# Three edits to a transformer-block kernel: waits behind attention, the order of the prologue, one tanh per attention step

## The diff under test

- Attention: one tanh per step over banks 0 to 3, with one semaphore step per attention step in both directions, in place of two tanhs over two banks each.
- Prologue: ScalarE norms the rows of chunks 2 and 3; TensorE turns the normed rows of the next chunk between two products of this one; the bias is added by a one-row product into the projection's bank, and GpSimd's four additions are gone; only the heads of the first key group are turned ahead of attention, the others in the steps of the first unit, as are the sums of the values and the tails; the heads of the second chunk are turned over five steps; VectorE's order follows.
- Behind attention: the store of the normed rows of the last chunk goes from SyncE's queue to ScalarE's; the sizes for the decay (`lam`) and their exp are computed among the shared expert's work and not ahead of the routing; the placing of the last chunk stands one piece of the shared expert earlier.

```diff
@@ gpsimd
-                pool.wait_ge(bo_loaded, 16)
-                for c in range(NC):
-                    pool.wait_ge(xna_ready, c + 1)
-                    xc = X[:, CT * c:CT * (c + 1), :]
-                    pool.tensor_tensor(xc, xc, bo[:].unsqueeze(1).to_broadcast([P, CT, C]), ALU.add).then_inc(bias_added, 1)
@@ tensor, prologue (turn_normed is the body that stood in the loop)
+                turn_normed(0)
+                for c in range(NC):
                     pe.wait_ge(xnaT_ready, c + 1)
...
                     for r in range(CT):
+                        if c and r == CT // 2 and c + 1 < NC:
+                            turn_normed(c + 1)
...
+                    if c == 0:
+                        turn_normed(1)
                 pe.wait_ge(qkv_copied, NT)
-                for j in range(NT):
-                    last = pe.matmul(PS[:, 0, 0:G * VW], consts[:, where["wide"][0] + P - j:where["wide"][0] + 2 * P - j],
-                                     V[:, :, j, :], start=(j == 0), stop=(j == NT - 1))
-                last.then_inc(sums_psum, 1)
@@ new helpers, called inside the first unit
+                def sum_values():
+                    bank = spare_bank()
+                    for j in range(NT):
+                        last = pe.matmul(PS[:, bank, 0:G * VW], consts[:, where["wide"][0] + P - j:where["wide"][0] + 2 * P - j],
+                                         V[:, :, j, :], start=(j == 0), stop=(j == NT - 1))
+                    last.then_inc(spare_psum, 1)
+                def sum_tails():
+                    bank = spare_bank()
+                    pe.wait_ge(vrep_ready, 1)
+                    for g in range(G):
+                        last = pe.matmul(PS[:, bank, g * NT:(g + 1) * NT], ya[:, g // 2, (g % 2) * P:(g % 2 + 1) * P], const("tail"),
+                                         start=True, stop=True, skip_group_check=True)
+                    last.then_inc(spare_psum, 1)
@@ project
+                    pe.matmul(PS[:, bank, 0:C], ones_row, bo[0:1, :], start=True, stop=False)
...
-                                         start=(h == 0), stop=(h == CH - 1))
+                                         start=False, stop=(h == CH - 1))
@@ scores
+                    if n:
+                        pe.wait_ge(tanh_done, n)
                     for pr in range(2):
-                        if n:
-                            pe.wait_ge(tanh_done, 2 * n + pr - 1)
                         for hh in range(2):
...
-                        last.then_inc(scores_ready, 1)
+                    last.then_inc(scores_ready, 1)
@@ order of the pieces
+            FIRST_HEADS = ((8, 0, 1), (2, 3), (9, 4, 5), (6, 7))
+            first_heads_at = {0: (2, 3), 3: (9,), 5: (4,), 6: (5,), 7: (6,), 8: (7,)}
+            sums_at, tails_at = 1, 4
-                for a in range(QK // 2):
+                for a in FIRST_HEADS[0]:
                     turn_heads(0, a)
...
-                                if g == 2 and s == 3:
-                                    turn_heads(1, 0)
-                                    turn_heads(1, 1)
-                                if g == 3:
-                                    turn_heads(1, 2 * s + 2)
-                                    turn_heads(1, 2 * s + 3)
+                                if u == sums_at:
+                                    sum_values()
+                                if u == tails_at:
+                                    sum_tails()
+                                for a in first_heads_at.get(u, ()):
+                                    turn_heads(0, a)
...
+                                if u >= 11:
+                                    turn_heads(1, 2 * (u - 11))
+                                    turn_heads(1, 2 * (u - 11) + 1)
@@ scalar
+                    if 1 <= c < NC - 1:
+                        act.wait_ge(normals_ready, 1)
+                        for r in range(CT):
+                            t = CT * (c + 1) + r
+                            last = act.activation(xna[(c + 1) % 2][:, r, :], X[:, t, :], ACT.Identity, scale=rsa[:, t:t + 1], bias=sha[:, t:t + 1])
+                        last.then_inc(xna_ready, 1)
...
-                    for pr in range(2):
-                        act.wait_ge(scores_ready, 2 * n + pr + 1)
-                        act.activation(PR[:, n % 3, 2 * pr:2 * pr + 2, cols(v, s):CW], PS[:, S0 + 2 * pr:S0 + 2 * pr + 2, cols(v, s):CW], ACT.Tanh,
-                                       scale=1.0 / (SOFT_CAP * D ** 0.5)).then_inc(tanh_done, 1)
+                    act.wait_ge(scores_ready, n + 1)
+                    act.activation(PR[:, n % 3, :, cols(v, s):CW], PS[:, S0:S0 + 4, cols(v, s):CW], ACT.Tanh,
+                                   scale=1.0 / (SOFT_CAP * D ** 0.5)).then_inc(tanh_done, 1)
@@ vector, prologue and the first unit
                 lengths(0)
-                normalize(2)
                 rotate(0)
-                normalize(3)
                 split(0)
...
                         lengths(1)
+                        take_value_sums()
+                        take_heads(0, 9)
+                        take_tails()
+                        rotate(1)
+                        take_heads(0, 4)
+                        take_heads(0, 5)
                         take_sums(0, 0)
+                        take_heads(0, 6)
                         divide(0, 0)
-                        rotate(1)
+                        take_heads(0, 7)
+                        split(1)
                         take_sums(0, 1)
                         divide(0, 1)
-                        split(1)
@@ behind attention: sync, tensor, scalar, vector
-            store_normed(sp, K0)
...
+            place(K0)
             shared_in(K0, 1)
-            place(K0)
...
-            act.wait_ge(lam_abs, 1)
-            act.activation(lam[:, 1, :], lam[:, 0, :], ACT.Exp, scale=-1.0).then_inc(lam_exp, 1)
...
             turned_rows(K0)
+            store_normed(act, K0)
...
+            act.wait_ge(lam_abs, 1)
+            act.activation(lam[:, 1, :], lam[:, 0, :], ACT.Exp, scale=-1.0).then_inc(lam_exp, 1)
             experts(0)
...
             norm_rows(K0)
-            lambdas()
...
             last_tokens(K0)
+            lambda_sizes()
             shared(K0, 2)
+            lambdas()
             shared_add(K0)
```

More of the change, by code:

```diff
@@ L159, in hybrid_kernel @@
             sem, ("c_loaded", "w_loaded", "r_loaded", "bo_loaded", "wo_loaded", "presets", "zero_ready"))
-        xna_ready, xnaT_psum, xnaT_ready, qkv_psum, qkv_copied, bias_added, sums_psum, vrep_ready = map(
-            sem, ("xna_ready", "xnaT_psum", "xnaT_ready", "qkv_psum", "qkv_copied", "bias_added", "sums_psum", "vrep_ready"))
+        xna_ready, xnaT_psum, xnaT_ready, qkv_psum, qkv_copied, ones_ready, sums_psum, vrep_ready = map(
+            sem, ("xna_ready", "xnaT_psum", "xnaT_ready", "qkv_psum", "qkv_copied", "ones_ready", "sums_psum", "vrep_ready"))
         early_exps, early_sel, early_tw, early_tanh = map(sem, ("early_exps", "early_sel", "early_tw", "early_tanh"))
@@ L188, in hybrid_kernel @@
             sem, ("o95_loaded", "ov_psum", "ov_added", "results_free", "combined", "stats_ready"))
+        normals_ready = sem("normals_ready")
         row_tile, recur_tile, half_rows, half_routed = map(sem, ("row_tile", "recur_tile", "half_rows", "half_routed"))
@@ L355, in hybrid_kernel @@
             bo = sb("bo", [P, C])
+            ones_row = lrow[0:1, 0:P]
+            sha = sb("sha", [P, NT])
             nw = sb("nw", [P, 2, D])
@@ L408, in hybrid_kernel @@
             half_at = dict(rows=45, logits=47, exps=49, place=51)
-            turned_values = ((6, 10, 14), (10, 18, 26), (16, 29, 39), (14, 18, 25), (11, 18, 28))
+            turned_values = ((8, 11, 15), (10, 18, 26), (16, 29, 39), (14, 18, 25), (11, 18, 28))
+            FIRST_HEADS = ((8, 0, 1), (2, 3), (9, 4, 5), (6, 7))
+            first_heads_at = {0: (2, 3), 3: (9,), 5: (4,), 6: (5,), 7: (6,), 8: (7,)}
+            sums_at, tails_at = 1, 4
             turned_heads = (31, 31, 32, 32, 33, 36, 36, 37, 37, 38)
@@ L456, in _, with turn_normed @@
                 pe.wait_ge(c_loaded, 16)
-                for c in range(NC):
+                def turn_normed(c):
                     pe.wait_ge(xna_ready, c + 1)
@@ L491, in turn_heads @@
                 def turn_heads(c, a):
-                    if a == 0:
+                    if a == (0 if c else FIRST_HEADS[0][0]):
                         pe.wait_ge(parts_ready, c + 1)
@@ L519, in project @@
                     bank = spare_bank()
+                    if u == 0 and r == 0:
+                        pe.wait_ge(ones_ready, 1)
+                        pe.wait_ge(bo_loaded, 16)
+                        pe.wait_ge(wo_loaded, 16)
+                    pe.matmul(PS[:, bank, 0:C], ones_row, bo[0:1, :], start=True, stop=False)
                     pe.wait_ge(spare_taken, output_piece[u])
-                    if u == 0 and r == 0:
```

(75 more changed lines are left out.)

## What the kernel has to compute

```python
def attn(x):                       # x: layernorm(tokens), 2048 x 256; 16 heads, 4 key groups, D = 16
    q, k, v = x @ Wq.T, x @ Wk.T, x @ Wv.T
    q = rope(rmsnorm(q, q_norm_w)); k = rope(rmsnorm(k, k_norm_w))
    att = q @ k.T / sqrt(D)        # causal
    att = 50 * tanh(att / 50)      # masked scores go to -50
    att = softmax(att)
    return (att @ v) @ Wo.T + bo
x = x + attn(layernorm(x))
x = x + ffn(layernorm(x))          # 64 experts, 6 chosen per token, 96 slots each, plus a shared expert
x = x + recurrence(layernorm(x))   # decay = exp(-8 softplus(-Lam) sigmoid(x @ Wa.T + ba))
x = x + ffn(layernorm(x))
```

## Baseline

| | |
|---|---|
| time, median of 3 | 1268.62 us (1262.45 to 1269.94) |
| the profiled execution's own time | 1265.15 us |
| its span | 1263.3 us |
| TensorE busy | 999.8 us, 79% |
| ScalarE busy | 736.6 us, 58% |
| VectorE busy | 526.6 us, 42% |
| GpSimd busy | 425.0 us, 34% |
| first tanh to last tanh's start | 64.5 to 607.1 us |

### Profiler output for the unedited kernel

How to read it: one execution, slowest core, us unless ns; L and a number is a source line. 1 busy time by engine, 2 the same in 40 slices (tenths; PEclk the granted TensorE clock), 3 DMA queues, 4 the chain that set the end, 5 groups by cost and what they waited for, 6 DMA issues and landing times.

```text
span 1263.3 us, 20263 instructions
## 1 busy us (share of the span) xinstructions
PE 999.8 (79%) x7236; PEld 645.7 (51%) x7236; DVE 526.6 (42%) x1581; ACT 736.6 (58%) x974; POOL 425.0 (34%) x408
## 2 busy tenths in 40 slices
PE   4886868777888789887464999964687864999978
PEld 2633313332234445544244999952444443999966
DVE  7745341147121234422241333338876841333325
ACT  2285988999999999999401444414444400444430
POOL 3100000000222005135213556530199985555650
PEclk9878888999999999999786999976788977999997
DMA  9991000000111002000294999748233343999948
GB/s 351 395 392 50 1 1 1 1 17 1 36 45 49 18 1 100 20 18 7 73 298 135 297 302 280 184 95 265 94 118 113 113 123 106 249 302 282 265 54 329
DMA packets 94949, 176.22 MB, mean 139 GB/s; under 512 B 13134, under 2 KB 46895, under 8 KB 94848
## 3 DMA queue, kind: packets, MB, share of 16 engines
q1 hardware_dynamic: 58432, 130.55, 30.4%
q0 software_dynamic: 23616, 28.44, 10.6%
q10 hardware_dynamic: 12800, 15.93, 4.5%
HBM read 107.30 MB, written 83.72 MB: 151 GB/s over the span
## 4 chain that ended last, share of the span: by engine, by line
PE 27%; POOL 11%; issue 4%; DVE 3%; DMA 2%; SPq 2%; DVEq 1%; ACT 0%; POOLq 0%; ACTq 0%
PE PS L1424 14%; PE PS L1435 8%; POOL expert_in L334 8%; POOL pause L342 2%; PE PS L1411 2%; SPq L1219 1%; PE PS L1464 1%; SPq L1220 1%; PE PS L1480 1%; DMA spare_space<-expert_out 1%; PE PS L1513 1%; DMA XE<-expert_in 1%; DMA expert_out<-ob,yidx 1%; DMA expert_in<-xp,didx 0%; POOL expert_out L1310 0%
## 5 line engine op out<-in xcount | busy, mean ns | idle before, releaser
L334 POOL DMA_INDIRECT expert_in<-xp,didx x192 | 194.3, 1012 | 605.8 <-ACT PR L749 478.3
L744 ACT ACTIVATE PR<-PS 128x1024 f32<-128x1024 f32 (+3 forms) x312 | 278.9, 972 | 48.5 <-PE PS L623 38.8
L749 ACT ACTIVATE PR<-PR 128x2048 f32<-128x2048 f32 (+3 forms) x156 | 275.9, 1770 | 0.0
L1310 POOL DMA_INDIRECT expert_out<-ob,yidx x128 | 180.6, 1411 | 147.2 <-ACT ob L1625 106.6
L640 PE MATMUL PS<-PR,V 128*32 128x512 f32 (+3 forms) x768 | 98.4, 588 | 42.6 <-ACT PR L749 42.6
L1868 DVE SCALAR_TENSOR_TENSOR gta<-gth,PS 88x192 f32<-88x192 f32 x128 | 44.8, 350 | 193.0 <-ACT gth L1615 193.0
L620 PE MATMUL PS<-QT,KT 96*128 96x512 bf16 (+3 forms) x384 | 107.7, 371 | 12.9 <-ACT PR L744 10.4
L1615 ACT ACTIVATE gth<-PS 88x192 f32<-88x192 f32 x128 | 41.9, 327 | 107.2 <-PE PS L1424 107.2
L1424 PEld LDWEIGHTS PS<-XT,spare_space 128*88 128x88 f32 x960 | 91.9, 163 | 8.8 <-issue 2.6
L1625 ACT ACTIVATE ob<-PS,wslot 96x256 f32<-96x256 f32 x128 | 60.2, 470 | 61.5 <-PE PS L1435 59.2
L645 PE MATMUL PS<-PR,V 128*32 128x256 f32 x960 | 66.0, 388 | 37.8 <-ACT PR L749 37.6
(11 more groups left out here) (266 smaller groups left out, 1550.9 us busy)
## 6 DMA issues: line engine op xcount, KB each, us to landing
spare_space<-in_wgu SPq DMA_DIRECT2D x60, 352.0 KB
expert_out<-zero SPq DMA_DIRECT2D x2, 8256.0 KB, 50.3
expert_in<-zero SPq DMA_DIRECT2D x2, 7776.0 KB, 39.1
XE<-expert_in ACTq DMA_DIRECT2D x32, 486.0 KB
WGU<-in_wgu SPq DMA_DIRECT2D x44, 352.0 KB
spare_space<-expert_out SPq DMA_DIRECT2D x24, 512.0 KB, 6.1
spare_space<-in_wd SPq DMA_DIRECT2D x60, 176.0 KB
shared_space<-in_wgu SPq DMA_DIRECT2D x24, 352.0 KB
```

The costliest lines, as they stand in the source:

```text
L334: pool.indirect_dma_start(out=buf_d[f], out_offset=bass.IndirectOffsetOnAxis(ap=didx[b][:, r, j:j + 1], axis=0), in_=xp[b][:, r, :], in_of ...
L744: act.activation(PR[:, n % 3, 2 * pr:2 * pr + 2, cols(v, s):CW], PS[:, S0 + 2 * pr:S0 + 2 * pr + 2, cols(v, s):CW], ACT.Tanh, scale=1.0 / ...
L749: act.activation(PR[:, n % 3, :, lo:CW], PR[:, n % 3, :, lo:CW], ACT.Exp, scale=SOFT_CAP).then_inc(exp_done, 1)
L1310: pool.indirect_dma_start(out=y_d[f], out_offset=bass.IndirectOffsetOnAxis(ap=yidx[:, n % 4, j:j + 1], axis=0), in_=ob[:, i % EU, :], in_o ...
```

## Measured

Run time went down by 0.53%.

The changed kernel took 1260.68 us, the median of 5 runs (1259.05 to 1263.31). The kernel before took 1268.62 us in the median of its 5 runs on the same chip. The ratio is 0.9947, with a 95% interval of 0.9923 to 0.9970, so the change makes the kernel about half a per cent faster. The profiled execution has a span of 1259.0 us, against 1263.3.

What follows compares the result with a forecast made beforehand. ScalarE was taken to bound the kernel through attention. Gains of 2 + 7 + 7 + 8 us less 24 left nothing; a lean of a few microseconds to the faster side gave 1263 us, range 1245 to 1284.

Steps and rivals of the forecast that it cites:

- a lean of a few microseconds: Whole kernel: tilted to the faster side because idle time at group changes may partly be covered by score banks already filled.
- ScalarE bounds the kernel through attention: Attention: between the named gaps, ScalarE's tanh and exp follow each other without a pause; elsewhere VectorE and TensorE set the pace.
- One tanh of four banks saves almost nothing, 2 us: Attention: back-to-back instructions already hide their start, so one tanh in place of two saves 2 us in all.
- The coarser handover costs 24 us: Attention: about 11 us new idle time at eight group changes, 13 where TensorE's clock is lower or extra pieces intervene.
- Of 14 us at the start I keep 7: Prologue: about 14 us less before the first tanh; a slower first unit leaves 7 at the second unit's start.
- 7 more at the gaps of the second and third units: Attention: heads turned earlier take most of the 5.86 us ahead of the third unit and a smaller gap, 7 together.
- Behind attention 8 us: After attention: the 3.27 us wait for biases and the decay arithmetic go, and placing comes sooner, 8 us saved.
- The strongest rival in the prediction: Attention: handover stalls ScalarE about 0.35 us in nearly all 156 steps, some 54 us, giving about 1295; slower by over 1%: 0.25.

## Review

### Why the prediction was near, and which of its terms were not

The measured outcome, 7.9 us faster, is the difference of two large effects. The other prologue alone took the kernel from 1267.7 to 1243.2 us, 24.5 us faster. The single tanh took most of it back: with the two tanhs put back in the changed kernel it took 1243.0 us, 17.6 less. The cause of that loss is the coarser handover of the score banks, 25.6 us, against 8.0 that the saved instruction gives. The edits behind attention were worth 0 to 3 us.

The forecast of 1263 us met the time by luck. Its terms added up to nothing, and only a lean of a few microseconds stood behind the faster side. The gain of the prologue was taken 10 us too low and the saved instruction 6 too low; the edits behind attention were taken 5 to 8 us too high, and the cost of the handover nearly 2 too low.

- *ScalarE bounds the kernel through attention.* This held. Where the waits ahead of its tanhs grew, attention grew: with two instructions and one handover they were 47.7 us inside attention and it lasted 564.6 us, with two handovers 30.2 and 544.2.
- *One tanh of four banks saves almost nothing, 2 us.* Too small. ScalarE is free 1.77 us behind the start of one tanh of 2048 columns and 1.81 us behind the start of the pair (1.76 where the same tanh has no wait ahead of it). That is 0.05 us in each of 156 steps, 8 us, and keeping the single handover while using two instructions took 8.0 us longer. I had compared the pair with the exp, which reads SBUF and frees ScalarE after 1.80, and not with a tanh. The Trainium skill, "ScalarE: Activation LUTs", section "What ACT_TABLE_LOAD costs", gives 186 ns plus 0.833 ns per column for an activation with immediate operands and an overlap of about 93 ns between neighbours, which leaves 93 ns a saved instruction, an estimate of 15 us here. The trace shows 50 ns for these tanhs out of PSUM, and the trace decides.
- *The coarser handover costs 24 us, all of it new idle time: 11 at eight group changes and 13 elsewhere.* The mechanism was right. TensorE may write the next scores only when the whole tanh is over. The four matmuls take 1.04 us, 1.30 with both handovers, and only an exp that runs longer hides them. The exp of the last diagonal step frees ScalarE after about 0.6 us, so a wait of 0.67 us stands in every group change of the second and third units, beside a second one ahead of the group. By the time the size was right too: two tanh instructions with one handover per step took 25.6 us longer than two instructions with two handovers. The idle time alone grew by less, from 30.2 us inside attention with two tanhs to 47.8 with one: 8.8 us at the eight group changes, 1.1 at each and not 1.4, and 8.7 elsewhere.
- *Of 14 us at the start I keep 7, since the first unit becomes slower, and 7 more at the gaps of the second and third units.* This is the largest miss, 14 us forecast for the prologue against 24.5 measured. The first tanh moved by 15.2 us, as forecast, but the discount was wrong: the first unit became shorter and not longer. It took 56.5 us before, 51.1 in the changed kernel and 50.2 with the new prologue alone. I had also placed the waits wrongly. The 8.98 us wait at 106.53 us stands ahead of the first unit's last group and not of the second unit, which started at 121.01. The 5.86 us wait at 191.36 stands inside the second unit and not ahead of the third. With the new prologue alone the second unit starts 21.9 us earlier and the third 26.0, in the changed kernel 20.6 and 20.2. In the kernel before, TensorE stood at the first of these waits until VectorE had split the second chunk's heads into their parts:

```profile
103.42 1.73 PEld L497 LDWEIGHTS PS<-identb,parts 128*96 128x96 bf16 x16 [7.18 <-DVE parts L875]
```

- *Behind attention 8 us.* This term failed as well, 0 to 3 us measured. The wait for the biases went, the decay arithmetic left the path, the placing came sooner, and the first dispatch stood 16.9 us behind the block's start and not 22.8. But the first expert waits for the load of its inputs, the load waited for the store of the last slots, and that store stood behind 44 weight transfers in SyncE's queue: issued at 658.53 us though its rows had been gathered by 649.2, landed 12.60 us later. I had read the routing as the path. In the kernel before the chain that ended last ran through SyncE's weight transfers and the store of the normed rows behind them, and I had not asked what else the load waits for. With the one store of the last slots moved to ScalarE's queue the kernel took 1253.7 us, 7.0 us less. The Trainium skill, "DMA: Bandwidth & Descriptors", section "Queues, rings and completion order", says that each DMA engine takes turns between the queue rows that have work, packet by packet. By that rule a small transfer on the other queue passes the backlog: the trace agrees, with 6.3 us from the store's issue to its landing, against 12.60 on SyncE's queue. "Issuing engines are not separate DMA queues" in the same page of the Trainium skill says that all of them interleave on the same 16 engines; the load of the inputs shows that side, with 10.11 us where it took 4.17.
- *A cost that I left out.* The bias is now a one-row product ahead of each projection. From the end of the last values to the next block's first transfer it was 8.3 us before (611.98 + 1.53 to 621.78) and 10.4 after (605.17 + 1.53 to 617.08), at a granted clock of 0.53 (613 to 622 us) and 0.50 (606 to 617 us). Two rows of TensorE in the kernel after:

```profile
613.12 1.22 PE L544 MATMUL PS<-bo,lrow 1*128 1x256 f32 x2
614.26 2.08 PE L547 MATMUL PS<-wo,av 128*128 128x256 f32 x4
```

Each of the two projections there has 1.22 us more of TensorE's time. What the same product costs in the steps of attention was not isolated.

The strongest rival in the prediction, a stall of 0.35 us in nearly every step and about 1295 us, did not come: 98 of the 156 tanhs of the changed kernel have no wait, since a full exp covers 1.80 us and the handover needs 1.30. (Its own sum, 54 us less 24 on 1268.62, gives 1299.)

### What to carry to other kernels

Joining two instructions of a producer and consumer pair also joins their handovers. Where back-to-back instructions already overlap, the saved instruction gave 0.05 us a step, 8.0 us in all, and the coarser handover cost 25.6. It costs wherever the other work between two handovers is shorter than the refill. So look at the short steps of the trace (here the last ones on the diagonal) before two handovers are made one.

Before an edit ahead of a wait is priced, list all that the wait needs. A small transfer that everything waits for does not belong behind a queue full of prefetches, and a faster path into such a queue gained 0 to 3 us here. Count the steps before a wait is placed in a stage: a wait put down to the wrong unit leads to the wrong discount.

When a change bundles several edits, a small total says little about its parts: here minus 24.5 and plus 17.6 us stood behind minus 7.9 (the medians are of separate launches and add up to within 1 us).

### What the runs showed of the hardware

- A tanh of 1024 columns out of PSUM took about 1.0 us from start to end, but two in a row freed ScalarE after 1.81 us together and one of 2048 columns after 1.76: only 0.05 us of fixed time a neighbour is left to save.
- VectorE was slower beside GpSimd's additions of the bias. In the kernel before, a product of 128x1024 elements took 3.21 us beside such an addition, and the same line took 1.22 us for the second chunk, when GpSimd did nothing. In the kernel after, without the addition, it took 1.23 us. The lines, before and after:

```profile
31.48 3.53 POOL L447 TENSOR_TENSOR X<-X,bo 128x1024 f32<-128x1024 f32 x1 [5.77 <-DVE sact L821]
32.87 3.21 DVE L849 TENSOR_TENSOR ra<-shared_space,rot 128x1024 f32<-128x1024 f32 x1
...
158.79 1.22 DVE L849 TENSOR_TENSOR ra<-shared_space,rot 128x1024 f32<-128x1024 f32 x1
```

```profile
31.17 1.23 DVE L878 TENSOR_TENSOR ra<-shared_space,rot 128x1024 f32<-128x1024 f32 x1
```

- TensorE's granted clock was 1.00 from 0 to 40 us with the new prologue, and 0.91 before; from 60 to 120 us it was 0.94 in the kernel after and 0.74 before. Part of the prologue's gain may be time at the higher level (2.4 GHz) in place of the lower; how much was not isolated.
- One stretch at the lower level shows what it can cost. TensorE was busy for 16.4 of the 20 us before 484 us at a granted clock of 1.00; then the clock was 0.53 for 14 us, in the kernel with the new prologue and two tanhs. ScalarE waited 4.20 and 3.22 us there. In the changed kernel the same pieces of work ran at 1.00, and the largest wait among them was 1.97 us.
